# Last stage of a two-layer kernel: when the time mixing's exponentials run, where the shared part is kept, and which engine adds x

### What does this kernel compute?

```python
# layer 1 (W-shapes: x is 2048 x 128, hidden 512, E = 8 experts, K = 2 of them for a token)
xn = _layernorm(x)
rvk = xn @ W_rvk.T;  r, v, k = split(rvk, 3)
# for each token t:  p = max(pp, u + k);  e1 = exp(pp - p);  e2 = exp(u + k - p)
#                    y = (e1 * aa + e2 * v) / (e1 * bb + e2)
#                    p2 = max(pp + w, k);  e1 = exp(pp + w - p2);  e2 = exp(k - p2)
#                    aa, bb, pp = e1 * aa + e2 * v, e1 * bb + e2, p2
s = (sigmoid(r) * y) @ W_out.T

combine = softmax weights of the two best experts, else 0
shared = gelu(xn @ ws1 + bs1) @ ws2 + bs2
out = sum over e of combine[:, e] * (gelu(xn @ w1[e] + b1[e]) @ w2[e] + b2[e])
x = x + s * silu(out + shared)
```

### What was edited?

The four exponentials of the time mixing are put behind the last shared chunk on ScalarE, and VectorE's 11 mixing steps ahead of its last copy of the shared part go to the tiles. The shared part is stored to rows 0 to 2047 of the first accumulator before the tiles are added, so this accumulator is cleared only in its spare rows, and its sum needs one addition fewer at the end. ScalarE's queue loads the second accumulator, SyncE's the first. GpSimd does the addition of `x`.

```diff
-        MIX_AT_SHARED = (13, 13, 0, 11)
+        MIX_AT_SHARED = (13, 13, 0, 0)
...
+                elif n == 3:
+                    sp.dma_start(acc_d[0][T:T + P], zeros[:, 0:D]).then_inc(acc_clear, 16)
                 else:
-                    sp.dma_start(acc_d[n - 3].rearrange("(a p) d -> p a d", p=P),
+                    sp.dma_start(acc_d[1].rearrange("(a p) d -> p a d", p=P),
                                  zeros[:, 0:D].unsqueeze(1).broadcast_to([P, TT + 1, D])).then_inc(acc_clear, 16)
...
             sp.wait_ge(rwkv_ready, 1)
-            for i in range(2):
-                sp.wait_ge(added[i], 16 * len(range(i, NT1, 2)))
+            sp.wait_ge(added[0], 16 * len(range(0, NT1, 2)))
             for c in range(NCH):
-                for i in range(2):
-                    sp.dma_start(acc_in[i][:, QC * c:QC * (c + 1)].rearrange("p (a d) -> p a d", a=TPC),
-                                 acc_d[i][QC * c:QC * (c + 1)].rearrange("(a p) d -> p a d", p=P)
-                                 ).then_inc(acc_in_ready[c], 16)
+                sp.dma_start(acc_in[0][:, QC * c:QC * (c + 1)].rearrange("p (a d) -> p a d", a=TPC),
+                             acc_d[0][QC * c:QC * (c + 1)].rearrange("(a p) d -> p a d", p=P)
+                             ).then_inc(acc_in_ready[c], 16)
...
-            pool.wait_ge(acc_clear, 32)
+            pool.wait_ge(acc_clear, 16 * 2)
+            pool.wait_ge(shared_out, 16)
             for j in range(NT1):
...
+            for i in range(NCH):
+                ts = slice(TPC * i, TPC * (i + 1))
+                pool.wait_ge(rest_ready, i + 1)
+                pool.tensor_tensor(x[:, ts, :], x[:, ts, :], xn[:, ts, :], ALU.add).then_inc(x2_ready, 1)
...
             for c in range(NCH):
-                if c == NCH - 1:
-                    act.wait_ge(exps_wanted, 1)
-                    act.activation(old_w, old_w, ACT.Exp)
-                    act.activation(new_w, new_w, ACT.Exp)
-                    act.activation(keep_w, keep_w, ACT.Exp)
-                    act.activation(add_w, add_w, ACT.Exp).then_inc(exps_ready, 1)
                 for a in range(FT):
...
+            act.wait_ge(exps_wanted, 1)
+            act.activation(old_w, old_w, ACT.Exp)
+            act.activation(new_w, new_w, ACT.Exp)
+            act.activation(keep_w, keep_w, ACT.Exp)
+            act.activation(add_w, add_w, ACT.Exp).then_inc(exps_ready, 1)
             act.wait_ge(lay1_in, 32)
             act.wait_ge(y1_ps, NCH)
+            act.wait_ge(y1_read, NCH)
+            act.dma_start(acc_d[0][0:T].rearrange("(a p) d -> p a d", p=P), moe_t[:, :, :]).then_inc(shared_out, 16)
...
             give(NT1 - 1)
+            act.wait_ge(rwkv_ready, 1)
+            act.wait_ge(added[1], 16 * len(range(1, NT1, 2)))
+            for c in range(NCH):
+                act.dma_start(acc_in[1][:, QC * c:QC * (c + 1)].rearrange("p (a d) -> p a d", a=TPC),
+                              acc_d[1][QC * c:QC * (c + 1)].rearrange("(a p) d -> p a d", p=P)
+                              ).then_inc(acc_in_ready[c], 16)
...
                 dve.wait_ge(acc_in_ready[i], 32)
-                link(dve.tensor_tensor(moe[:, c], moe[:, c], acc_in[0][:, c], ALU.add))
-                dve.tensor_tensor(moe[:, c], moe[:, c], acc_in[1][:, c], ALU.add).then_inc(moe_ready, 1)
+                dve.tensor_tensor(moe[:, c], acc_in[0][:, c], acc_in[1][:, c], ALU.add).then_inc(moe_ready, 1)
...
-                link(dve.tensor_tensor(xn[:, ts, :], bank[i][:, :].rearrange("p (a d) -> p a d", a=TPC),
-                                       moe_t[:, ts, :], ALU.mult))
-                dve.tensor_tensor(x[:, ts, :], x[:, ts, :], xn[:, ts, :], ALU.add).then_inc(x2_ready, 1)
+                dve.tensor_tensor(xn[:, ts, :], bank[i][:, :].rearrange("p (a d) -> p a d", a=TPC),
+                                  moe_t[:, ts, :], ALU.mult).then_inc(rest_ready, 1)
```

More of the change, by code:

```diff
@@ L602, in two_layers @@
         acc_clear = sem("acc_clear")
+        shared_out = sem("shared_out")
+        rest_ready = sem("rest_ready")
         dispatched = sem("dispatched")
```

### Where does the old version spend its time?

The page is one execution under the profiler, slowest core; times in us unless marked ns, Lnnn a source line. Parts: engine busy times, 40 slices in busy tenths (PEclk is TensorE's granted clock), DMA queues, the critical chain, the costliest instruction groups (busy, mean ns, idle before and its releaser), DMA issues.

```text
span 769.2 us, 14628 instructions
## 1 busy us (share of the span) xinstructions
PE 667.4 (87%) x5062; PEld 346.6 (45%) x5062; DVE 594.8 (77%) x1352; ACT 453.5 (59%) x922; POOL 206.9 (27%) x208
## 2 busy tenths in 40 slices
PE   4867889989898889999999999989868897998970
PEld 1522333332323434555444454433334466997960
DVE  6699989999999878878698698784224978787615
ACT  4400156757676666656768768787643643776741
POOL 7500230000000770032220310100000576466770
PEclk9955599999999999999999999989898996899995
DMA  5348443010111101023222220120033012344436
GB/s 146 86 119 137 131 91 90 1 49 12 56 47 60 29 11 37 29 61 67 57 43 70 46 55 18 23 59 3 1 120 101 26 49 66 52 62 58 55 34 165
DMA packets 59194, 46.53 MB, mean 60 GB/s; under 512 B 6305, under 2 KB 51617, under 8 KB 59121
## 3 DMA queue, kind: packets, MB, share of 16 engines
q1 hardware_dynamic: 48562, 36.32, 17.9%
q0 software_dynamic: 10560, 9.29, 8.3%
HBM read 27.96 MB, written 17.43 MB: 59 GB/s over the span
## 4 chain that ended last, share of the span: by engine, by line
PE 46%; DVE 29%; DMA 7%; issue 7%; POOL 5%; ACT 5%; ACTq 0%; SPq 0%; POOLq 0%; DVEq 0%
DVE part_max L1233 14%; PE bank L1710 13%; PE bank L1695 8%; PE bank L1676 7%; DMA acc_d<-arena,add_to 5%; PE bank L1699 2%; PE bank L1811 2%; POOL token_of L921 2%; PE bank L1680 2%; PE bank L1601 1%; ACT arena L1021 1%; PE bank L1591 1%; PE bank L1797 1%; PE bank L1635 1%; PE bank L1760 1%
## 5 line engine op out<-in xcount | busy, mean ns | idle before, releaser
L1021 ACT ACTIVATE arena<-bank 128x512 f32<-128x512 f32 (+3 forms) x640 | 299.3, 538 | 183.0 <-PE bank L1699 108.6
L1233 DVE TENSOR_REDUCE part_max<-bank 128x1 f32<-128x512 f32 (+3 forms) x640 | 350.0, 602 | 43.6 <-PE bank L1676 21.7
L1676 PE MATMUL bank<-k_stack,q_stack 60*128 60x512 bf16 (+3 forms) x640 | 188.0, 380 | 22.0 <-DVE part_max L1233 19.8
L1695 PE MATMUL bank<-q_stack,k_stack 60*128 60x512 bf16 (+3 forms) x640 | 172.8, 357 | 3.8 <-ACT arena L1021 3.4
L1710 PE MATMUL bank<-arena,v_aug 128*32 128x512 f32 (+3 forms) x1280 | 155.9, 560 | 4.8 <-ACT arena L1021 4.6
L1676 PEld LDWEIGHTS bank<-k_stack,q_stack 60*128 60x128 bf16 x640 | 50.1, 94 | 131.9 <-DVE part_max L1233 112.9
L1695 PEld LDWEIGHTS bank<-q_stack,k_stack 60*128 60x128 bf16 x640 | 50.3, 95 | 70.0 <-ACT arena L1021 57.3
L955 POOL DMA_INDIRECT acc_d<-arena,add_to x39 | 61.8, 1585 | 37.6 <-ACT arena L1098 30.1
L1680 PE MATMUL bank<-hide_q,ident_b 64*128 64x128 bf16 x512 | 71.5, 236 | 0.0
L935 POOL DMA_INDIRECT sums_d<-arena,token_of x16 | 25.3, 1584 | 170.6 <-DVE arena L1344 163.2
L1699 PE MATMUL bank<-hide_k,ident_b 64*128 64x128 bf16 x512 | 58.8, 221 | 0.0
(11 more groups left out here) (271 smaller groups left out, 766.1 us busy)
## 6 DMA issues: line engine op xcount, KB each, us to landing
arena<-in_fc_dram SPq DMA_DIRECT2D x32, 256.0 KB, 2.8
rows_d<-arena SPq DMA_DIRECT2D x3, 890.5 KB, 6.8
lay1b<-rows_d SPq DMA_DIRECT2D x13, 205.5 KB, 2.7
acc_d<-zeros SPq DMA_DIRECT2D x2, 1088.0 KB, 5.7
q_stack<-in_w_dram SPq DMA_DIRECT2D x1, 2048.0 KB, 9.0
arena<-acc_d SPq DMA_DIRECT2D x8, 256.0 KB, 4.8
q_stack<-q_d SPq DMA_DIRECT2D x32, 48.0 KB
q_stack<-max_part SPq DMA_DIRECT2D x96, 2.0 KB
```

The source lines that it names most:

```text
L1021: act.activation(probsT[:, n % NP, lo:QC], bank[2 + n % 3][:, lo:QC], ACT.Exp).then_inc(probsT_ready, 1)
L1233: dve.reduce_max(part_max[:, k % 3, j % 2 * (G // 2) + j // 2, a, kc:kc + 1], bank[MAX_BANKS[n % 3]][:, 0:w], AX.X).then_inc(max_read, 1)
L1676: mm = pe.matmul(bank[MAX_BANKS[n % 3]][:, 0:w], q_stack[rows, c, slot, P * a:P * (a + 1)], k_stack[rows, g, QC * kc:QC * kc + w], start=T ...
L1695: mm = pe.matmul(bank[2 + n % 3][:, lo:QC], k_stack[rows, g, P * kt:P * (kt + 1)], q_stack[rows, c, slot, lo:QC], start=True, stop=True)
```

### How long did it take before?

| | before |
|---|---|
| time, median of 3 runs | 770.2 us (762.67 to 775.19) |
| time of the profiled execution | 771.01 us |
| its span | 769.2 us |
| busy PE / DVE / ACT / POOL, share of the span | 87% / 77% / 59% / 27% |

### What was predicted before the run?

Bounds: rows behind GpSimd's dispatches at the start, indirect additions in the middle, VectorE's work and the accumulators' landing at the end. Sum: 770.2 - 0.5 - 2.5 + 0.3, or 767.5 us; range 760 to 773 us.

### Faster or slower?

Run time went up by 0.76%.

| | before | changed |
|---|---|---|
| median of the runs made together | 766.38 us (20 runs) | 770.92 us (20 runs) |
| ratio to before, 95% interval | 1 | 1.0076 (1.005 to 1.0102) |
| span of the profiled execution | 769.2 us | 763.0 us |

The change makes the kernel 0.76% slower. The two profiled executions, taken alone, say the opposite, but two single executions can't decide it: GpSimd's first dispatch began at 603.1 us in the one and at 597.3 us in the other, behind code that differs only in the smaller clear of the first accumulator, and single executions of either kernel differ by up to 18 us. So spans are not compared here; stretches of the last stage are, each from an event inside it. The ratios leave out runs over 1.5% above the fastest of their kernel, and the medians take all runs in, so that the two need not agree.

The account below looks back on a forecast made before the run.

Parts of the forecast that it names:

- the one on the end: Behind the last tile: half as many VectorE operations and loads on two queues, counted as 2.5 us gained.
- the 5.5 us of VectorE work saved: Behind the last tile: two of four VectorE operations per chunk go, 8 times 0.69 us, not all counted as gained.
- GpSimd's addition, estimated at a quarter of 4.2 us: At the end, behind the last multiplication: a quarter of the 4.2 us of a 128x2048 operation.
- At the start: First tile: TensorE waits for rows behind GpSimd's unchanged dispatches, so moving the exponentials gains only 0.5 us.
- The middle: The tiles: VectorE's added mixing steps fit beside 39 indirect additions; nothing or half a microsecond lost, 0.3 us in the sum.
- The rival that the prediction named: Start of the tiles: shared part's store delays dispatches and rows, TensorE's clock is lower; some 6 us together, about 773 us.

### Why was the prediction wrong?

The forecast was a gain of 2.7 us; the kernel became 0.76% slower. The main cause of the measured slowdown: the change makes GpSimd add `x`, so that GpSimd works until the end, and the program does not end before GpSimd's closing DRAIN has. This DRAIN ended 7.34 to 7.36 us behind GpSimd's last operation in all eight profiles. Before, it ran hidden behind the last loads and VectorE's work; with the change it ends 5.0 us behind the landing of the last store, and the other engines' last signals follow it (762.8 and 763.0 us). With VectorE adding `x` and everything else changed, the kernel took 765.33 us, the changed kernel 770.47 us and the kernel before 766.50 us on the same chip. And a GpSimd operation of 0.11 us put at the end of the kernel before, with no work moved, made it slower by 0.62% (0.24 to 1.0%).

The step that failed is the one on the end, which counted 2.5 us gained from half as many VectorE operations behind the last tile and from loads on two queues. It took the end of the program to be the landing of the last store. It did price GpSimd's addition behind the last multiplication, but what GpSimd does after it stood at nothing, without a reason. Up to the landing the step held: from the issue of SyncE's load to SyncE's branch behind the last landing it was 18.2 us before (750.61 to 768.8) and 15.9 us after (741.88 to 757.8), 2.3 us less. Then the wait at the block's end rose from 0.2 to 5.0 us. In these two profiles that is 2.5 us lost, where 2.5 us were to be gained. The closing instruction was there to be read in the trace of the kernel before, under the line of the block: 9.2 us on GpSimd, and 13 ns on SyncE.

Inside that step, two smaller things. Of the 5.5 us of VectorE work saved, about 1.8 us went into a later start: the first chunk reached VectorE 5.9 us behind SyncE's issue (741.88 to 747.80 us) instead of 4.1 us. Before, VectorE's work had begun not with the issue at 750.61 us, from where the prediction counts it, but with this row:

```profile
754.72 0.69 DVE L1537 TENSOR_TENSOR v_aug<-v_aug,arena 128x512 f32<-128x512 f32 x1 [15.38 <-DMA arena<-acc_d]
```

The likely reason, not tried alone: ScalarE's queue issues its four loads from 740.03 us, ahead of SyncE's, the first chunk needs one of each, and SyncE's loads now landed 6.5 us behind their issue in the median, where the eight had taken 4.8 us. And GpSimd's addition, estimated at a quarter of 4.2 us, took 1.17 us at least and 1.62 us at most:

```profile
L964 POOL TENSOR_TENSOR x<-x,xrow x4: 1172/1362/1622, 750.0 to 754.3; 128x512 f32<-128x512 f32 x4
```

At the start the prediction had the rows as the bound, and GpSimd's dispatches untouched by the change, and counted 0.5 us. The bound was right: TensorE's wait for the rows grew from 1.33 to 9.89 us. The size came out as well, 58.3 us from the first dispatch to the first addition becoming 57.9 us, but by luck: the dispatches were not untouched, they took 1.3 us less with VectorE idle beside them, and the load of the rows came 1.2 us later behind the store of the shared part. The exponentials and mixing steps moved alone, without that store, gave a ratio of 0.9955 (0.9911 to 0.9998) and shorten the stretch to 56.7 us (600.3 to 657.0); with the store it is 57.9 to 58.4 us in the four profiles that have both.

The middle, where the mixing steps moved into the tiles were counted as 0.3 us lost, can't be told from nothing. The 39 indirect additions took 83.4 and 84.2 us in the changed kernel, 91.6 and 84.3 us with VectorE adding `x`, which is the same code there, and 88.0 us with the exponentials and mixing steps moved alone; they took 86.0 us before, and 87.8 us in the kernel before with one small operation at its end, which again has the same tiles.

The rival that the prediction named, a delay by the store together with a lower clock at the first tiles, was not what made it slower. The store did delay the rows' load by 1.2 us, which the faster dispatches made up. The first products of the first tile took 2.05 us in both kernels, at a granted clock of 0.50, the lower of the two levels (1.2 GHz). In the changed kernel the clock fell from 1.00 during the 9.89 us wait for the rows; before, it had fallen already, during a wait of 3.77 us behind the exponentials, ahead of the last shared chunk.

Open: the end accounts for about 2.5 us against the kernel before. The comparison of 20 runs each measured 0.76% (0.5 to 1.02%, or 3.8 to 7.8 us), a second one, of 12 and 23 runs, 0.44% (0.08 to 0.8%, or 0.6 to 6.1 us); the medians differ by 4.5 and 4.0 us. The second interval holds 2.5 us, the first lies above it. No stretch of the profiles shows the rest, and one of 2 us would be hidden by the differences between single executions.

### What carries over to other kernels?

Look at what each engine still does at the program's end, its closing DRAIN included, before giving it the last piece of work. An engine that finished early may have a tail that costs nothing only because it is hidden; here GpSimd would have to be done some 7.4 us ahead of the last landing. And where single executions vary by more than the change, compare stretches from an event inside the stage, and let the ratios of many runs say which way it went.

### What did the runs show of the hardware?

The closing DRAIN of GpSimd ended 7.34 to 7.36 us behind its last operation, whether that was an indirect DMA of 1.55 us, an addition of 1.17 us or a clear of 0.11 us; VectorE's took 0.73 us and SyncE's 13 ns. A DRAIN of GpSimd need not be long: the one at the start of the kernel before, among GpSimd's first clears and ahead of all its transfers, took 0.17 us.

```profile
L1879 POOLq DRAIN  x1: 169/169/169, 0.4 to 0.4; - x1
```

What makes the closing one long stays open; whether it is as long in a program without GpSimd's transfers was not tried. The Trainium skill, page "VectorE: DVE Perf Modes", section "The DRAIN you can't avoid", tells of DRAINs of about 12 ns on all five engines, which the runtime's preamble and postamble bring. At the end of the block here SyncE's DRAIN (13 ns) is of that size, GpSimd's (7.5 to 9.2 us) is not, and the measurement decides.

GpSimd and VectorE slowed each other: GpSimd's first two additions of `x` took 1.55 and 1.62 us beside VectorE's additions, the last two 1.17 us each behind them, and a VectorE addition took 1.07 us beside GpSimd's, where the same one took 0.68 us with VectorE adding `x`. The Trainium skill, page "SBUF — State Buffer", section "SBUF: two separate sides", says that a VectorE operation with two SBUF inputs and a GpSimd operation that reads SBUF exclude each other on a shared pair of ports; the trace agrees, with 1.07 us for 0.68 us and 1.62 us for 1.17 us.
